# Relation pass with one chunk in 64 fetched row by row by SP, and the last attention batch's softmax steps moved

## The edit

In the first stage the gather indices of every 64th chunk are turned into rows and written to a small DRAM table, `fetch_lists`. In the relation pass SP loads one such list a round, reads its 128 numbers into registers four at a time, and issues one 1 KB transfer for each into slot 63; GpSimd leaves that slot out. Chunks with padding only (1661 to 1663) aren't gathered in either pass. In the attention pass the softmax steps for the last batch stand at later chunks of the batch before it.

```diff
+FILLED = -(-E // P)
+FOUR = 4
+LATE_AT = {9: 18, 12: 20, 13: 21, 14: 22, 15: 23, 17: 24, 19: 25, 20: 26, 22: 27, 24: 28, 26: 29, 27: 30, 28: 31}
...
+                    def own_chunks():
+
+                        v.wait_ge(edges_done, 1)
+                        v.tensor_copy(own[:, :], index[:, SLOTS - 1:CHUNKS:SLOTS]).then_inc(own_ready, 1)
...
+                    v.wait_ge(own_turned, 1)
+                    v.tensor_copy(lists[:, :], psI[0:CHUNKS // SLOTS, :])
...
+                    pe.wait_ge(own_ready, 1)
+                    pe.transpose(psI[0:CHUNKS // SLOTS, :], own[:, :], ident[:, :]).then_inc(own_turned, 1)
...
+                @block.sync
+                def _(sp):
+                    def load_list(i):
+                        sp.dma_start(list_now[:, :], fetch_lists[ds(i, 1), :]).then_inc(list_in, 16)
+
+                    def fetch(i, more):
+
+                        sp.wait_ge(list_in, 16 * i + 16)
+                        sp.sem_inc(fetch_go, 1)
+                        for j in range(0, P, FOUR):
+                            _, from_rows = nc.values_load_multi_w_load_instructions(
+                                list_now[0:1, j:j + FOUR], engines=[mybir.EngineType.SP], min_val=0, max_val=R * NR - 1,
+                                skip_runtime_bounds_check_because="a source times eight plus a type, both in range")
+                            if more and j + FOUR == P:
+                                load_list(i + 1)
+                            for k, from_row in enumerate(from_rows):
+                                sp.dma_start(rows[j + k:j + k + 1, SLOTS - 1, :], rel_table[ds(from_row, 1), :]).then_inc(fetched[k % 2], 16)
+
+                    sp.dma_start(fetch_lists, lists[:, :]).then_inc(lists_out, 16)
+                    sp.wait_ge(lists_out, 16)
+                    load_list(0)
+                    fetch(0, True)
+                    with sp.Fori(1, ROUNDS2 - 1) as i:
+                        sp.wait_ge(product, SLOTS * i + 2)
+                        fetch(i, True)
+                    sp.wait_ge(product, SLOTS * (ROUNDS2 - 1) + 2)
+                    fetch(ROUNDS2 - 1, False)
...
                         for s in range(g * GRP, (g + 1) * GRP):
+                            if s == SLOTS - 1 or isinstance(i, int) and i * SLOTS + s >= FILLED:
+                                continue
                             pool.indirect_dma_start(
...
+                    def combine_round(i):
                         for s in range(SLOTS):
                             c = i * SLOTS + s
                             if s % GRP == 0:
-                                pe.wait_ge(gathered[s // GRP], 16 * GRP * i + 16 * GRP)
+                                by_pool = GRP if s + GRP < SLOTS else GRP - 1
+                                pad = max(0, c + by_pool - FILLED) if isinstance(i, int) else 0
+                                pe.wait_ge(gathered[s // GRP], 16 * by_pool * i + 16 * (by_pool - pad))
+                            if s == SLOTS - 1:
+                                for k in range(2):
+                                    pe.wait_ge(fetched[k], 16 * P // 2 * i + 16 * P // 2)
                             pe.wait_ge(picked, c + 1)
...
@@ attention pass
                             for s in range(g * GRP, (g + 1) * GRP):
-                                gather(s, b)
+                                if not isinstance(i, int) or (2 * i + b) * BATCH + s < FILLED:
+                                    gather(s, b)
...
-                            if more and g == 1:
+                            if more and g == (3 if late else 1):
                                 take_logits(i + b, 1 - b)
-                            if more and g == 4:
+                            if more and g == (5 if late else 4):
                                 exponents(n + 1)
-                            if more and g == 6:
+                            if more and g == (7 if late else 6):
                                 keep_old_shares(n + 1, 1 - b)
...
-                            if more and s == 9:
+                            if more and s == (LATE_AT[9] if late else 9):
                                 turn_logits(n + 1)
...
-                                if s == 28:
+                                if s == (LATE_AT[28] if late else 28):
                                     shares(n + 1)
                                     old_shares(n + 1)
...
-                    body(BATCHES // 2 - 1, 0)
+                    body(BATCHES // 2 - 1, 0, late=True)
```

More of the change, by code:

```diff
@@ L103, in gnn_kernel @@
     edge_rows = dram("edge_rows", [CHUNKS, 5, P])
+    fetch_lists = dram("fetch_lists", [CHUNKS // SLOTS, P], I32)
     whole_rows = dram("whole_rows", [BATCHES, HEADS * BATCH])
@@ L170, in gnn_kernel @@
         local = at(gather_of, "s2_local", [P, CHUNKS + AHEAD])
+        lists = at(gather_of, "s2_lists", [CHUNKS // SLOTS, P], I32)
         weight = at(gather_of, "s2_weight", [P, CHUNKS + AHEAD])
@@ L185, in gnn_kernel @@
             psT = [bank(st, f"s1_psT{b}", HALVES, P) for b in range(2)]
+            psI = bank(st, "s1_psI", P)
+            own = at(st, "s1_own", [P, CHUNKS // SLOTS])
+            own_ready, own_turned = sem("s1_own_ready"), sem("s1_own_turned")
             psO = [bank(st, f"s1_psO{k}", R * P, banks=2) for k in range(HALVES)]
@@ L282, in step @@
                             pair_nodes()
+                            own_chunks()
                     v.memset(blank[:, :, :], 0.0).then_inc(cleared, 1)
@@ L340, in gnn_kernel @@
             pick = at(st, "s2_pick", [P, PICKS, P])
+            list_now = at(st, "s2_list_now", [1, P], I32)
+            lists_out, list_in, fetch_go = sem("s2_lists_out"), sem("s2_list_in"), sem("s2_fetch_go")
+            fetched = [sem(f"s2_fetched{k}") for k in range(2)]
             part = [bank(st, f"s2_part{k}", HALVES, P) for k in range(PARTS)]
@@ L361, in _ @@
                             for g in range(b * GROUPS // 2, (b + 1) * GROUPS // 2):
-                                act.wait_ge(gathered[g], 16 * GRP * i)
+                                act.wait_ge(gathered[g], 16 * (GRP if g < GROUPS - 1 else GRP - 1) * i)
                             stage(i, b)
@@ L380, in _, with later_round @@
                             gathers(0, g, True)
-                    with pool.Fori(1, ROUNDS2) as i:
+                    def later_round(i):
                         for b in range(2):
@@ L385, in _ @@
                                 gathers(i, g, False)
+                    with pool.Fori(1, ROUNDS2 - 1) as i:
+                        later_round(i)
+                    later_round(ROUNDS2 - 1)
                 @block.tensor
                 def _(pe):
-                    pe.sem_inc(product, 2)
-                    with pe.Fori(0, ROUNDS2) as i:
+                    def combine_round(i):
                         for s in range(SLOTS):
@@ L400, in _ @@
                             mm.then_inc(product, 1)
+                    pe.sem_inc(product, 2)
+                    with pe.Fori(0, ROUNDS2 - 1) as i:
+                        combine_round(i)
+                    combine_round(ROUNDS2 - 1)
                 @block.vector
@@ L1311, in _ @@
                         gather(s, 1)
-                    with pool.Fori(1, BATCHES // 2) as i:
+                    with pool.Fori(1, BATCHES // 2 - 1) as i:
                         gathers(i, 0)
                         gathers(i, 1)
+                    gathers(BATCHES // 2 - 1, 0)
+                    gathers(BATCHES // 2 - 1, 1)
                 @block.scalar
@@ L1330, in take_logits @@
                     def take_logits(i, b):
-                        act.wait_ge(gathered[b], LANDED * i + LANDED)
+                        pad = max(0, (2 * i + b + 1) * BATCH - FILLED) if isinstance(i, int) else 0
+                        act.wait_ge(gathered[b], LANDED * i + LANDED - 16 * pad)
                         act.activation(logits_now[:, :, :, :], rows[:, b * BATCH:(b + 1) * BATCH, D:EXT].rearrange("p s (k h) -> p k h s", k=2),
@@ L1342, in keep_old_shares, with body @@
                         act.activation(old_share[:, b, :], psW[b][:, P:P + BATCH], ACT.Copy).then_inc(old_ready, 1)
-                    def body(i, b, more=True, most=True):
+                    def body(i, b, more=True, most=True, late=False):
                         n = 2 * i + b
@@ L1413, in combine, with body @@
                         mm.then_inc(product, 1)
-                    def body(i, b, more=True):
+                    def body(i, b, more=True, late=False):
                         n = 2 * i + b
@@ L1418, in body @@
                             combine(n, s)
-                            if more and s == 9:
+                            if more and s == (LATE_AT[9] if late else 9):
                                 turn_logits(n + 1)
-                            if more and s == 15:
+                            if more and s == (LATE_AT[15] if late else 15):
```

(32 more changed lines are left out.)

## The computation

```python
def _L0_gnn_ref(h, weight, edge_src, edge_dst, edge_rel, edge_norm):
    msg = h[edge_src] * edge_norm[:, None]
    seg = edge_rel * N + edge_dst
    agg = jax.ops.segment_sum(msg, seg, num_segments=R * N)
    ...
    out = jnp.einsum('rnbi,rbio->nbo', agg, W)

def _L1_gnn_ref(x, edge_index, W, att_src, att_dst, bias):
    ...
    alpha = jax.nn.leaky_relu(a_src[src] + a_dst[dst], negative_slope=0.2)
    amax = jax.ops.segment_max(alpha, dst, num_segments=n)
    ...
    ex = jnp.exp(alpha - amax[dst])
    denom = jax.ops.segment_sum(ex, dst, num_segments=n)
    w = ex / denom[dst]
    msg = xp[src] * w[..., None]
    agg = jax.ops.segment_sum(msg, dst, num_segments=n)
    ...

edge_index = jnp.stack([src, dst])
x = x + _L0_gnn_ref(_layernorm(x, axis=-1), L0_gnn_weight, src, dst, edge_type_8, edge_weight)
x = x + _L0_ffn_ref(...)
x = x + _L1_gnn_ref(_layernorm(x, axis=-1), edge_index, L1_gnn_W, ...)
x = x + _L1_ffn_ref(...)
```

## The kernel as it stood

| | |
|---|---|
| median of 3 runs | 6389.67 us (6386.35 to 6391.77) |
| profiled execution, its own time | 6383.17 us |
| profiled execution, span | 6381.4 us |
| busy: PE, DVE, ACT, POOL | 4629.2, 3901.1, 1841.2, 4173.5 us |
| relation gathers (line 372, POOL) | 1664, the first begins at 387.4 us, the last at 2475.8 us |
| attention gathers (line 1288, POOL) | 1664, the first begins at 3203.3 us, the last at 5297.4 us |

### One profiled run, no edit

The page is one execution under the profiler, slowest core; times in us unless marked ns, Lnnn a source line. Parts: engine busy times, 40 slices in busy tenths (PEclk is TensorE's granted clock), DMA queues, the critical chain, the costliest instruction groups (busy, mean ns, idle before and its releaser), DMA issues. The chain is left out here.

```text
span 6381.4 us, 113477 instructions
## 1 busy us (share of the span) xinstructions
PE 4629.2 (73%) x25073; PEld 3958.3 (62%) x25074; DVE 3901.1 (61%) x11545; ACT 1841.2 (29%) x4806; POOL 4173.5 (65%) x4605
## 2 busy tenths in 40 slices
PE   9965555555555556689837777777777776998999
PEld 4445555555555555579826666666665665897998
DVE  5565555555555556743277777777777777775332
ACT  3310000000000002423324444444444444675333
POOL 1157777777777776534477777777777773786444
PEclk9987777777777778889966777777777776999999
DMA  8853333333333334511154444444444444565444
GB/s 311 318 197 104 105 105 104 105 104 104 104 104 104 104 104 142 179 33 49 54 162 117 117 117 117 117 117 117 117 117 117 118 117 137 142 157 137 71 71 68
DMA packets 361158, 779.87 MB, mean 122 GB/s; under 512 B 87746, under 2 KB 219410, under 8 KB 347540
## 3 DMA queue, kind: packets, MB, share of 16 engines
q0 software_dynamic: 207360, 518.93, 31.2%
q1 hardware_dynamic: 126052, 141.83, 7.5%
q10 hardware_dynamic: 27440, 116.02, 4.9%
HBM read 561.42 MB, written 217.21 MB: 122 GB/s over the span
## 5 line engine op out<-in xcount | busy, mean ns | idle before, releaser
L372 POOL DMA_INDIRECT s_rows<-rel_table,s_staged x1664 | 1582.6, 951 | 521.2 <-issue 492.4
L1288 POOL DMA_INDIRECT s_rows<-xp_table,s_index x1664 | 1588.4, 955 | 506.8 <-issue 448.1
L398 PE MATMUL s_part<-s_pick,s_rows 128*128 128x128 f32 x6656 | 1194.5, 353 | 909.7 <-DMA s_rows<-rel_table,s_staged 720.0
L398 PEld LDWEIGHTS s_part<-s_pick,s_rows 128*128 128x128 f32 x6656 | 1107.0, 260 | 997.8 <-DVE s_pick L406 948.5
L1411 PE MATMUL s_part<-s_pick,s_scaled 128*128 128x128 f32 x6656 | 1422.3, 371 | 374.5 <-DVE s_scaled L1576 355.3
L1411 PEld LDWEIGHTS s_part<-s_pick,s_scaled 128*128 128x128 f32 x6656 | 1192.9, 263 | 569.3 <-issue 279.0
L419 DVE TENSOR_TENSOR sums<-sums,s_part 128x256 f32 x1666 | 702.7, 422 | 936.6 <-PE s_part L398 757.9
L1591 DVE SCALAR_TENSOR_TENSOR sums<-sums,s_old_share,s_part 128x256 f32 x1666 | 793.8, 476 | 353.6 <-PE s_part L1411 211.9
L1324 ACT ACTIVATE s_apart<-window,s_local 128x128 f32<-128x128 f32 x1664 | 531.5, 390 | 1151.2 <-PE s_part L1411 1091.8
L1576 DVE TENSOR_TENSOR s_scaled<-s_rows,s_psW 128x256 f32<-128x256 f32 x1664 | 678.2, 408 | 83.0 <-issue 82.0
L406 DVE TENSOR_SCALAR s_pick<-window,s_local,s_weight 128x128 f32<-128x128 f32 x1669 | 632.3, 379 | 14.0 <-issue 0.2
(11 more groups left out here) (351 smaller groups left out, 5264.5 us busy)
## 6 DMA issues: line engine op xcount, KB each, us to landing
rel_table<-s_rows ACTq DMA_DIRECT2D x98, 1024.0 KB, 4.2
sums<-exp_rows SPq DMA_DIRECT2D x212, 132.0 KB, 2.1
s_rows<-rel_table,s_staged POOLq DMA_INDIRECT x1664
s_rows<-xp_table,s_index POOLq DMA_INDIRECT x1664
s_edges<-edge_rows SPq DMA_DIRECT2D x208, 80.0 KB
xp_table<-s_xp ACTq DMA_DIRECT2D x49, 264.0 KB, 2.4
x_rows<-s_skip SPq DMA_DIRECT2D x49, 259.0 KB, 3.3
s_x<-in_x SPq DMA_DIRECT2D x98, 128.0 KB
```

Of the source, the lines that this page charges most:

```text
L372: pool.indirect_dma_start(out=rows[:, s, :], out_offset=None, in_=rel_table[:, :], in_offset=bass.IndirectOffsetOnAxis(ap=staged[:, 2 * s ...
L398: mm = pe.matmul(part[s % PARTS][:, k, :], rows[:, s, k * P:(k + 1) * P], pick[:, s % PICKS, :], start=True, stop=True)
L1288: pool.indirect_dma_start(out=rows[:, b * BATCH + s, :], out_offset=None, in_=xp_table[0:NR, :], in_offset=bass.IndirectOffsetOnAxis(ap=in ...
```

## Expected

GpSimd's gathers, about 1.25 us a chunk, were taken to pace the relation pass. The terms -35 - 4.5 + 1.5 = -38 us gave 6352 us, between 6341 and 6368 us, with a 0.80 chance of over 0.2% faster.

## Measured

Faster: a run takes 0.57% less time than it did.

The kernel after took 6352.21 us (median of 3 runs, 6348.77 to 6356.2) against 6389.67 us before: 37.5 us less, a ratio of 0.9943 with a 95% interval of 0.9923 to 0.9962. The profiled execution took 6348.77 us, its span is 6346.9 us, 34.5 us under the span of before.

The account below looks back on a forecast made before the run.

Parts of the forecast that it names:

- 28 gathers at 1.2525 us, 35 us: Relation pass: 26 gathers moved off GpSimd and two more padding chunks skipped take 35 us off the path ending the pass.
- SP just keeps up: Relation pass: SP's 128 row transfers and 32 loads take 44 to 72 us a round, within 79 us between slot uses.
- The way to slower: Relation pass: 0.47 us per number and 0.45 us per transfer put SP 38 us over each round; slower had chance 0.15.
- The end of the attention pass: After the last gather: three fewer gathers end VectorE's 7.24 us wait 3.8 us earlier, later softmax steps help; 4.5 us saved.
- The new list: End of the first stage: making the list of rows for SP costs about 1.5 us.

## Afterwards

### Why the prediction was right

The kernel became faster because GpSimd set the pace of the relation pass, one gather per chunk every 1.25 us, and 28 of its 1664 gathers went away. The pass fell from 2098.2 to 2066.4 us. With SP's row fetch put in alone the kernel took 6355.95 us against 6382.96 us before it on the same chip, a ratio of 0.9959 (0.9945 to 0.9973): this part is the main cause. With 27 gathers simply left out (the kernel then leaves out the rows of slot 63 in all rounds but the first) and nothing put on SP, the pass took 2066.0 us, so it is the missing gathers that shorten it.

- **28 gathers at 1.2525 us, 35 us.** Measured 31.8 us in the profiled execution, and 31.8 to 35.0 us in four traces with 1636 to 1638 relation gathers each. The count of gathers times their spacing held within the 3 us by which two traces of the same pass differ. The Trainium skill, page "GPSIMD Engine Reference", section "Key points", calls GpSimd the only option for indirect and gather DMAs. This case shows a way around it, at a price: plain transfers from addresses in registers, one row each, did one chunk in 64.
- **SP just keeps up, 44 to 72 us of work against 79 us.** Measured 72.7 us a round, at the upper edge of that estimate, and partly by luck: the transfers took about 53 us of it where that edge counted 57 (0.42 us a row on average, of which 0.219 us is the issue), the loads about 19 us where it counted 15. A load of four numbers took 0.555 us. The forecast took 0.47 us from a gap on VectorE, which is not the length of a load: VectorE's load of one number took 0.305 us. The Trainium skill, page "DMA: Bandwidth & Descriptors", section "Latency and other measured facts", gives `tensor_load` a floor of about 600 ns and says that the compiler unrolls it four times by default to spread that cost. SP's loads of four, 464 to 732 ns with a median of 555, are near that floor and mostly under it, and the measurement decides. With nothing for SP to do the relation pass took 2066.0 us against 2066.4 us, so its work was hidden. The budget of 79 us was too wide, though: it left out that the last row must land and be multiplied before SP may start again. When SP set the pace, with two numbers a load, this took 2.9 us a round, so about 76 us were free for the 72.7 us of work.
- **The way to slower, each of the 128 numbers with its own load, 118 us a round and 7380 us in all.** It did not happen here, because one instruction brings four numbers. The mechanism was real: with two numbers a load SP's round took 106.6 us, the pass followed it, and the kernel took 7070.23 us. What kept SP out of the way was a slack of about 3.4 us in a round of 79 us, the time that it stood waiting for the slot.
- **The end of the attention pass, 4.5 us.** The forecast was that three gathers fewer end VectorE's wait after the last gather 3.8 us earlier and that later softmax steps let VectorE fill part of the rest. This term was right in sign and too large, and its reason was wrong in one half. The last two batches took 68.2 instead of 70.8 us on VectorE, 2.6 us less. The three gathers left out do more than all of it: with the steps back at their old places the same stretch took 65.7 us. They save 5.1 us, more than 3 x 1.25 us; the last gather, no longer one of padding, also landed sooner (3.1 instead of 4.8 us after it began). Moving the steps costs 2.5 us of that. In the trace the cost stands as a new wait of 2.71 us at the start of the last batch: VectorE waits for ScalarE's copy of the old shares, and ScalarE does that copy, 1.6 us after TensorE had them ready, only behind the selection matrices that wait for the end of the batch.
- **The new list, 1.5 us.** The first relation gather began 1.5 us later in the profiled execution, and between 0.2 us earlier and 1.3 us later than before in the traces of the four other variants that were run, all of which make the list. The cost is small, and its size is not settled.

That the total of 38 us met the measured 37.5 us within 1 us is luck. The terms as measured in the traces add up to about 33 us (31.8 + 2.6 - 1.5), the interval of the ratio alone spans 24 to 49 us, the last stage of the profiled execution was 8 us shorter without being touched, and the same relation pass varied by 3 us.

### What to carry to other kernels

Where one engine issues at a fixed price per chunk and all others wait for it, each chunk that an idle engine can take is worth about that price (31.8 to 35.0 us for 28 chunks at 1.25 us here); the idle engine must finish within one round of the pacing engine, the time until its buffer is free again included, and beyond that edge its own round becomes the pace at once. Count an idle engine's work by the instruction, loads of registers above all, and batch them. Before steps are moved later to fill a wait, shorten what is waited for and look again: the move may have lost its reason, and it can push the last of the steps behind work of the next batch.

### What was not expected of the hardware

- On SP a load of two numbers into registers took longer than a load of four: 732 ns median (1664 loads) against 555 ns (832 loads). On VectorE a load of one number took 305 ns (833 loads). Why is open.
- A gather of a chunk that holds only padding, whose 128 indices all name one row, landed later. From the start of the last gather to the end of its last packet it took 4.3 us in the relation pass and 4.8 us in the attention pass before the change, 3.8 and 4.2 us with SP's fetch alone, both with padding last, but 3.1 to 3.4 us in both passes of the four kernels that gather real edges last. The packets of the last three gathers took 453 and 505 ns on average before the change, those of the hundred gathers ahead of them 225 and 248 ns. ScalarE could accordingly take the logits 5.1 us after the start of the last gather before the change and 4.5 us with SP's fetch alone, but 3.4 us with real edges last and the steps at their old places. That the repeated row is the reason was not tried by itself.
